# Picking the first expert's rows with TensorE products beside the scattered dispatch

**Profiler page.** The page is one execution under the profiler, slowest core; times in us unless marked ns, Lnnn a source line. Parts: engine busy times, 40 slices in busy tenths (PEclk is TensorE's granted clock), DMA queues, the critical chain, the costliest instruction groups (busy, mean ns, idle before and its releaser), DMA issues.

```text
span 847.2 us, 14581 instructions
## 1 busy us (share of the span) xinstructions
PE 679.8 (80%) x4824; PEld 576.0 (68%) x4824; DVE 620.0 (73%) x1531; ACT 483.8 (57%) x1132; POOL 371.9 (44%) x602
## 2 busy tenths in 40 slices
PE   5059999963748999999999999999996509999992
PEld 4049999961436766667666776666775408999992
DVE  5527567537888999999999999999977715666653
ACT  2216456421267878888888887887862304564540
POOL 1611321213436666667666666666640351212211
PEclk9999999995987999999999999999998558999996
DMA  9874566951000000000000000000000034654305
GB/s 194 288 259 154 163 214 208 209 195 62 0 0 1 2 1 2 2 1 1 1 1 2 1 2 1 1 2 1 2 2 0 26 113 124 219 168 137 132 11 161
DMA packets 47805, 64.86 MB, mean 77 GB/s; under 512 B 4230, under 2 KB 41226, under 8 KB 47744
## 3 DMA queue, kind: packets, MB, share of 16 engines
q1 hardware_dynamic: 43904, 55.78, 22.0%
q0 software_dynamic: 3840, 8.32, 2.8%
HBM read 47.37 MB, written 18.91 MB: 78 GB/s over the span
## 4 chain that ended last, share of the span: by engine, by line
PE 54%; DVE 16%; ACT 11%; issue 10%; DMA 5%; POOL 3%; SPq 1%; POOLq 0%; DVEq 0%
PE ps L967 8%; ACT exps_ L699 8%; PE ps L928 6%; DVE nmax L1231 5%; PE ps L851 5%; PE ps L852 5%; PE ps L853 5%; PE ps L833 5%; PE ps L834 5%; PE ps L835 5%; PE ps L942 4%; POOL dispatched L489 2%; DMA dispatched<-zeros 2%; DVE exps_ L1251 2%; ACT weightsT L713 2%
## 5 line engine op out<-in xcount | busy, mean ns | idle before, releaser
L699 ACT ACTIVATE exps_<-ps,nmax 128x1024 f32<-128x1024 f32 (+7 forms) x256 | 191.1, 747 | 47.6 <-DVE nmax L1231 46.3
L1231 DVE TENSOR_REDUCE nmax<-ps 128x1 f32<-128x1024 f32 (+7 forms) x256 | 190.6, 745 | 33.3 <-PE ps L929 33.3
L559 POOL TENSOR_SCALAR exps_<-exps_,zlam,zrec 128x1024 f32<-128x1024 f32 (+7 forms) x128 | 120.6, 942 | 119.7 <-DVE zrec L1237 117.8
L928 PE MATMUL ps<-kst,qst 128*128 128x512 f32 (+3 forms) x384 | 131.0, 406 | 24.6 <-ACT exps_ L699 23.7
L967 PE MATMUL ps<-weightsT,vst 128*32 128x128 f32 x1152 | 150.0, 276 | 0.0
L509 POOL DMA_INDIRECT xpert_rows_by_assignment<-ysb,place x48 | 51.5, 1073 | 202.5 <-ACT ysb L634 187.3
L1144 DVE SCALAR_TENSOR_TENSOR hlo<-ps,hhi 128x320 fp32r<-128x320 f32 x128 | 62.9, 492 | 92.4 <-ACT hhi L626 92.4
L967 PEld LDWEIGHTS ps<-weightsT,vst 128*32 128x32 f32 x1152 | 115.6, 110 | 20.2 <-issue 11.0
L626 ACT ACTIVATE hhi<-ps 128x320 fp32r<-128x320 f32 x128 | 56.0, 438 | 112.7 <-PE ps L835 112.7
L851 PE MATMUL ps<-w2hi,hhi 128*128 128x256 f32 x384 | 107.7, 281 | 0.0
L852 PE MATMUL ps<-w2lo,hhi 128*128 128x256 f32 x384 | 106.5, 277 | 0.0
(11 more groups left out here) (142 smaller groups left out, 1235.9 us busy)
## 6 DMA issues: line engine op xcount, KB each, us to landing
w1raw<-in_L_ffn_w SPq DMA_DIRECT2D x16, 1024.0 KB, 5.4
w2raw<-in_L_ffn_w SPq DMA_DIRECT2D x16, 1024.0 KB, 8.4
dispatched<-zeros SPq DMA_DIRECT2D x2, 2570.0 KB, 20.9
dsp<-dispatched SPq DMA_DIRECT2D x16, 257.0 KB, 5.5
rows<-xpert_rows_by_assignment SPq DMA_DIRECT2D x16, 256.0 KB, 4.8
dsp<-dispatched SPq DMA_DIRECT2D x16, 128.5 KB, 5.3
xpert_rows_by_assignment<-zeros SPq DMA_DIRECT2D x1, 2048.0 KB, 9.6
x<-in_L_attn_x SPq DMA_DIRECT2D x2, 512.0 KB, 4.5
```

Source lines behind the costliest of these rows:

```text
L559: pool.tensor_scalar(e1, e1, zlam[:, b:b + 1], zrec[:, b, 1:2], ALU.mult, ALU.mult).then_inc(s_scaled, 1)
L699: act.activation(ex[u % UB][s][:, 0:n], score_region(u, s)[:, 0:n], ACT.Exp, bias=nmax[:, u % UB, s:s + 1], scale=1.0, accum_out=zsum[:, u ...
L928: pe.matmul(o[:, a:b], q, keys, start=True, stop=(b < n))
L1231: dve.tensor_reduce(nmax[:, u % UB, s:s + 1], score_region(u, s)[:, 0:n], AX_X, ALU.max, negate=True).then_inc(s_nm, 1)
```

**Timings so far.**

| | us |
|---|---|
| time, median of 3 runs (lowest to highest) | 850.73 (850.03 to 850.8) |
| the profiled execution, its time | 848.98 |
| its span | 847.2 |
| PE busy | 679.8 (80%) |
| DVE busy | 620.0 (73%) |
| ACT busy | 483.8 (57%) |
| POOL busy | 371.9 (44%) |

**Reference program.**

```python
def _moe_forward(x, Wg, w1, w2):
    B, T, d = x.shape
    S = B * T
    E, K = (NUM_EXPERTS, TOP_K)
    C = math.ceil(CAPACITY_FACTOR * S * K / E)
    xr = x.reshape(S, d)
    probs = jax.nn.softmax(xr @ Wg, axis=-1)
    gate_vals, expert_idx = jax.lax.top_k(probs, K)
    flat_e = expert_idx.reshape(-1)
    oh = jax.nn.one_hot(flat_e, E, dtype=jnp.int32)
    pos = jnp.sum((jnp.cumsum(oh, axis=0) - 1) * oh, axis=1)
    kept = pos < C
    ...
    dispatch_mask = dispatch_mask.at[flat_e, pos_w].set(slot.astype(jnp.int32), mode='drop')
    combine_weights = (gate_vals * kept.reshape(S, K)).T
    dispatched = xr[dispatch_mask.reshape(-1) % S].reshape(E, C, d)
    h = jax.nn.relu(jnp.einsum('ecd,edf->ecf', dispatched, w1))
    expert_out = jnp.einsum('ecf,efd->ecd', h, w2)
    ...
x = x + 0.5 * _L0_ffn_ref(_layernorm(x, axis=-1), ...)
x = x + _L0_attn_ref(_layernorm(x, axis=-1), ...)
x = x + 0.5 * _L0_ffn_ref(_layernorm(x, axis=-1), ...)
```

**Change tried.** Each normed tile is split into two fp32r parts, xhi on ACT and xlo on GpSimd; they lie in the buffers of the second expert's split weights. VectorE works out each token's place in the first expert (1 and more, 0 for none) and compares it with the numbers 1 to 320: one zero-one matrix of 128 by 320 a tile, which lies in the buffer of hhi. TensorE multiplies both parts of every tile with it and adds up over the 8 tiles in four PSUM banks, so the first expert's rows come out transposed and in two parts; VectorE copies them to dhi and dlo. The first expert's transpose and split go. The scatters stay, those of the first expert's rows too, as do all loads.

```diff
@@ constants, tiles and semaphores
+C_IOTA = C_NOWHERE + 4
+C_ROPE = C_IOTA + CAP
...
+    c[:, C_IOTA:C_IOTA + CAP] = 1.0 + np.arange(CAP)
...
+        first_place = sb("first_place", [P, NT])
...
+            chosen = hhi
+            xhi = w1hi[1][:, :, :].rearrange("p c f -> p (c f)").rearrange("p (t d) -> p t d", t=NT)
+            xlo = w1lo[1][:, :, :].rearrange("p c f -> p (c f)").rearrange("p (t d) -> p t d", t=NT)
@@ GpSimd, scatter(l), after the copies of rows1 to rows2, before the waits for the scatters
+                for g in range(NG):
+                    pool.wait_ge(s_xhi, NG * l + g + 1)
+                    ts = slice(g * GT, (g + 1) * GT)
+                    pool.tensor_tensor(xlo[:, ts, :], xn[:, ts, :], xhi[:, ts, :].bitcast(F32), ALU.subtract).then_inc(s_xlo, 1)
@@ ScalarE
             def router(l):
+                for g in range(NG):
+                    act.activation(xhi[:, g * GT:(g + 1) * GT, :], xn[:, g * GT:(g + 1) * GT, :], ACT.Copy).then_inc(s_xhi, 1)
                 for g in range(NG):
                     act.wait_ge(s_shift, NG * l + g + 1)
@@ TensorE
                     mm.then_inc(s_pos, 1)
+                    first_rows(l, g)
+
+            def first_rows(l, g):
+                for t in range(GT * g, GT * (g + 1)):
+                    if t % GT == 0:
+                        pe.wait_ge(s_xhi, NG * l + g + 1)
+                        pe.wait_ge(s_xlo, NG * l + g + 1)
+                    pe.wait_ge(s_chosen, NT * l + t + 1)
+                    for r, part in enumerate((xhi, xlo)):
+                        for c in range(DC):
+                            mm = pe.matmul(pbank(2 * r + c)[:, 0:CAP], part[:, t, c * P:(c + 1) * P], chosen[:, t, :], start=(t == 0), stop=(t == NT - 1))
+                if g == NG - 1:
+                    mm.then_inc(s_dT, 1)
...
-                transpose_rows(NE * l, 0)
@@ VectorE, router(l, g)
+                taken = picked[:, g * GT * NE:(g + 1) * GT * NE].rearrange("p (t e) -> p t e", e=NE)[:, :, 0]
+                dve.wait_ge(s_pick, NG * l + g + 1)
                 dve.wait_ge(s_pos, NG * l + g + 1)
                 before = pbank(5 + 2 * g)[:, 0:GT * NE].rearrange("p (t e) -> p t e", e=NE)
+                dve.scalar_tensor_tensor(first_place[:, ts], before[:, :, 0], 1.0, taken, ALU.add, ALU.mult).then_inc(s_first, 1)
...
                 dve.tensor_tensor(slot[:, :, ts], slotf[:, :, ts], drop[:, :, ts], ALU.add).then_inc(s_slot, 1)
+                dve.wait_ge(s_first, NG * l + g + 1)
+                for t in range(g * GT, (g + 1) * GT):
+                    dve.tensor_scalar(chosen[:, t, :], const[:, C_IOTA:C_IOTA + CAP], first_place[:, t:t + 1], None, ALU.is_equal).then_inc(s_chosen, 1)
@@ VectorE, experts(l)
                 split_lo(NE * l, 0)
-                split_rows(NE * l)
+                dve.wait_ge(s_dT, NE * l + 1)
+                dve.tensor_copy(dhi[:, :, :], ps[:, 0:DC, 0:CAP]).then_inc(s_dhi, 1)
+                dve.tensor_copy(dlo[:, :, :], ps[:, DC:2 * DC, 0:CAP]).then_inc(s_dsplit, 1)
```

More of the change, by code:

```diff
@@ L65 @@
 C_NOWHERE = C_CODE + TOPK * NT
-C_ROPE = C_NOWHERE + 4
+C_IOTA = C_NOWHERE + 4
+C_ROPE = C_IOTA + CAP
 C_END = C_ROPE + NT * 4 * 2 * HD
@@ L306, in build @@
         s_slot = sem("slots_ready")
+        s_xhi = sem("normed_hi_ready")
+        s_xlo = sem("normed_lo_ready")
+        s_first = sem("first_expert_places_ready")
+        s_chosen = sem("first_expert_selection_ready")
         s_scat = sem("rows_scattered")
```

**Outcome.** Faster: a run takes 1.5% less time than it did.

The changed kernel takes 836.77 us (835.21 to 837.65, 4 runs) beside 850.38 us before: a ratio of 0.9845, 95% interval 0.9817 to 0.9872. On another chip it took 836.01 us beside 849.92, 0.9831 (0.9812 to 0.9851). It is faster by 13.6 to 13.9 us, where about 20 were forecast. The profiled execution took 835.93 us, its span is 834.1 us.

What follows compares the result with a forecast made beforehand. Each dispatch was taken as a serial chain: scatters, readback, transposes, splits, then up. Transposes 11.1 and 12.2 us sooner, less lower-clock and subtraction costs, net about 20 us: 831 us, range 827 to 837.

Steps and rivals of the forecast that it cites:

- The mechanism: Dispatch, both layers: up starts near 39 and 687 us, the scatter chain stays, TensorE then waits for the second expert's rows.
- First term that was mis-sized: Second expert's rows land about 2.8 us after the request; their transposes begin 11.1 and 12.2 us sooner.
- the GpSimd subtractions: Second layer's first scatter may be pushed by 0 to 1 us; the first layer's has slack, waiting for zeroing.
- Second term that was mis-sized: TensorE, idle 2 to 4 us, may run down at the lower clock, giving back about 1 to 2.5 us a layer.
- The net: Gain of the two layers after what is given back: 8.5 to 10.5 and 9 to 11.5 us, about 20 us.

**Why the prediction was right in its direction and short in its size.**

- The mechanism was right. The prediction said that the first up-projection would move in front of the end of the scatters, that the scatter chain would stay, and that TensorE would then wait for the second expert's rows, because their transposes stand before down. So it is: up starts 14.8 us sooner in the first layer, at 39.40 us (39 was said), 13.2 us sooner in the second, and TensorE waits 4.3 and 3.3 us for the rows. The start of up itself no longer matters: with four more VectorE copies ahead of it, up started 3.3 and 3.4 us later in the two layers, the transposes of the second layer started 38.68 us after the normed tiles in place of 38.69, and the kernel took 832.6 us beside 848.0 before, ratio 0.9817 (0.9793 to 0.984), so no loss beside the changed kernel's 0.9831 (0.9812 to 0.9851) or 0.9845.
- The measured gain of 13.6 us (836.77 beside 850.38, ratio 0.9845 with 0.9817 to 0.9872) is the difference of two sums. The second expert's transposes start 9.7 us sooner in the first layer and 9.9 in the second (the second layer's less the 6.7 us that it inherits); the clock that the new wait drops takes 2.4 and 3.1 us back. 19.6 - 5.5 = 14.1 us, and the profiled spans differ by 13.1.
- First term that was mis-sized, and the larger: the arrival of the second expert's rows. The prediction had their transposes start 11.1 and 12.2 us sooner, with 2.8 us from the request to the landing; they start 9.7 and 9.9 us sooner. The 2.8 us was read from the first expert's rows, the only ones that ended a wait before. For the second expert's it is 4.2 us (49.17 to 53.41) and 3.6 us (690.54 to 694.18). That could have been read in the trace of before, which has the landing of these very rows: the issues at 48.84 and at 695.66 us, KB and us to landing.

```profile
dsp<-dispatched SPq DMA_DIRECT2D x1, 128.5 KB, 4.4
...
dsp<-dispatched SPq DMA_DIRECT2D x1, 128.5 KB, 3.9
```

With these, the first layer's transposes come out at 48.84 + 4.4 = 53.2 us, and they stand at 53.41. The starts that the prediction took for before, 62.94 and 710.89 us, are rows beside the right ones: the products of the transposes start at 63.08 and 710.73. With the second expert's rows asked for first it was 2.9 us in the first layer, and the kernel took 828.7 us, ratio 0.9769 (0.9745 to 0.9793), in place of 0.9831.

- The second layer's scatters also come later: the last request for rows stands 35.05 us after the normed tiles in place of 33.48, 1.6 us. The prediction allowed 0 to 1 us for the GpSimd subtractions. That size was right: with them left out, the last scatter was issued 30.07 us after the normed tiles in place of 30.84 (29.45 before the change), so they cost 0.8 us. The rest of the delay stood in no term and is not explained. The subtractions run for 4.30 us, and VectorE's router rows stand still meanwhile: a product of 64 elements a partition took 2.23 us in place of 0.22. The Trainium skill, page "SBUF — State Buffer", section "Who interferes with whom", says that a VectorE instruction with two inputs in SBUF contends with a GpSimd instruction that reads SBUF. The trace agrees: 2.23 us with the subtraction, 0.22 without it.
- Second term that was mis-sized: the clock. The prediction gave it 1 to 2.5 us a layer. (It set 1.54 us for six transposes after a wait against 0.66 after work; the 0.66 is a row of the chain, which has only a part of them, and the timeline has 0.82.) It cost 2.4 and 3.1 us by the trace, the upper end in the first layer and more than that in the second: the work from the second expert's transposes to its up took 11.25 and 11.91 us, 5.0 and 5.8 us of it at a granted clock of 0.50 (1.2 GHz), where it took 8.8 us at 1.00 (2.4 GHz) before. That the idle time and not the DMA traffic does this is shown by a run that filled the wait with 30 and 26 products of no use: both stretches took 9.2 us at a clock of 1.00, beside 379 and 255 GB/s, and the kernel took 831.6 us in place of 836.01 beside it on the same chip, ratios 0.9785 (0.9764 to 0.9807) and 0.9831 (0.9812 to 0.9851). The Trainium skill, page "TensorE: Matmul & The Clock Gate", section "What's actually happening", has the array's clock at 1.2 GHz when idle and at 2.4 GHz when busy; the trace agrees, with 0.50 and 1.00.
- The two terms together: the starts of the transposes fell short by 23.3 - 19.6 = 3.7 us, and the clock took 5.5 us where 2 to 5 were allowed. Both errors had the same sign. The net was put at 8.5 to 10.5 and 9 to 11.5 us a layer, and it is 7.25 and 6.8 us at the start of the second expert's up. The forecast ratio, 831 of 850.73, is 0.977; the range ended at 0.984, a hair short of the measured 0.9845.
- The main cause of the outcome: the first expert's up (8.9 and 9.6 us before) and its transposes and splits left the critical path, and the second expert's rows, which still come through all 16 scatters, took it over, so that 9.7 + 9.9 us and not 14.8 + 13.2 were to be had; a clock dropped by the wait for them then took 5.5 us back, of which 4.4 us came back in the time when the wait was filled.

What stays open: what sets the landing of the second expert's rows in the second layer, which took 3.6 us in one execution of the changed kernel and 4.3 in another, and 3.5 us when they were asked for first; and why the full-clock stretch takes 9.2 us in some runs and 8.8 to 8.9 in others. The loads beside it do not tell the two apart: it took 9.2 us beside 255 GB/s and 8.85 us beside 277. In the first the products of down start 0.118 us apart, in the second 0.113 us, and both distances also stand in the trace of before, in different experts. About 1 us of the gain (14.1 against 13.1) is lost in later stages and was not followed.

**What to carry to other kernels.**

When a stage is moved off the critical path, ask at once which transfer ends the next wait and time that one: the old trace has its landing even where nothing waited for it (4.4 us here, where the first load's 2.8 was taken). The order in which two loads are asked for can then be worth something, here 5.3 us, about half of it through the clock that the shorter wait spared. A new wait on TensorE has two prices, its length and the half clock behind it: here a wait of 3 to 4 us cost another 2 to 3 us. Filling it with products of no use gave 4.4 us back, and starting the work ahead of it later, so that it ended when the data came, lost nothing in the second layer and gave 3.1 us back there. Elementwise work put on GpSimd beside a chain of tiny VectorE instructions lengthened that chain here, by 0.7 us.

**What the runs showed of the hardware that was not expected.**

- In the place ahead of the second expert's transposes, the clock had fallen behind waits of 2.3 and 2.5 us, and held behind waits of 1.75, 2.0 and 2.0 us. It need not fall in the wait itself: with the subtraction left out, TensorE waited 4.03 us in the second layer, the granted clock was still 1.00 over the wait, and it was 0.50 from 692.6 to 695.6 us, after the transposes had run in 0.91 us.

```profile
687.70:691.60 3.90, 0.00 (x0) 0.00 (x0) 0.57 (x2) 3.90 (x8) 0.38 (x2) 1.00 0.82 238
692.60:695.60 3.00, 3.00 (x16) 3.00 (x15) 2.93 (x5) 0.00 (x0) 0.00 (x0) 0.50 0.96 311
```

- The granted clock shown early in a trace does not always go with the pace of the products. Before the change the stretch from 54.20 to 63.08 us shows a clock of 1.00, but its first products follow each other by 0.27 us, as in stretches at 0.50, and those from 58.24 us on by 0.15 us. It looks as if the shown clock was wrong there, which is argued and not shown; the distance between products is worth a look beside it.
- Two loads of rows, asked for within 1 us of each other, differ in landing by 1.3 us in the first layer: the second expert's rows took 4.24 us behind the first expert's, and 2.92 us when they went first. The 2 MB of zeros were requested behind both in either order.
